# Four of 36 sampled taps: a gather from a table in DRAM in place of one-hot products

## The edit

For units 1 to 7, only the first 32 taps are sampled by one-hot products; the last four taps, all of the fourth group, come by indirect transfers. GpSimd adds the three bf16 parts of the fourth group's table to fp32 and makes integer row numbers; SyncE stores that table (1024 rows of 64 numbers) in DRAM. GpSimd then issues four indirect transfers per unit, each of 128 rows, into one of three landing buffers: those of units 1 to 3 ahead of its value products, and those of unit u+4 ahead of the value products of unit u. ScalarE copies a landed buffer to the samples in place of the fifth PSUM group, and VectorE's key product waits for that copy. Unit 0 keeps all 36 taps as before. Cut to its core:

```diff
+BY_PE = 32
...
+        LANDED = J - BY_PE
+        landed = sb("landed", [P, 3 * LANDED * SLOT])
+        table32 = sb("table32", [P, 2 * B * SLOT])
+        row_index = sb("row_index", [P, T * LANDED], mybir.dt.uint32)
+        row_float = sb("row_float", [P, T * LANDED])
+        table_d = nc.dram_tensor("last_group_table", (B * N, SLOT), F32).ap()
...
+        landing = lambda u: landed[:, u % 3 * LANDED * SLOT:(u % 3 + 1) * LANDED * SLOT]
...
-                    js = slice(part * J // PARTS, (part + 1) * J // PARTS)
+                        sp.wait_ge(s_gp, group_number(u - 2, part) + 1)
+                    js = slice(part * BY_PE // PARTS, (part + 1) * BY_PE // PARTS)
...
+                if u == 1:
+                    sp.wait_ge(g0.sem, g0["table32"])
+                    sp.dma_start(table_d.rearrange("(m p) n -> p m n", p=P),
+                                 table32[:].rearrange("p (m n) -> p m n", n=SLOT)).then_inc(d_table, 16)
...
+            pool_e.wait_ge(v0.sem, v0["index"])
+            for b in range(B):
+                of_image = lambda ap: ap.rearrange("p (b h j) -> p b h j", b=B, h=NH)[:, b]
+                ins = nc.gpsimd.tensor_scalar(of_image(row_float[:]), of_image(index[:])[:, :, BY_PE:], float(b * N), None, ALU.add)
+            ins.then_inc(g0.sem, g0.step("rowfloat"))
+            pool_e.wait_ge(g0.sem, g0["rowfloat"])
+            nc.gpsimd.tensor_copy(row_index[:], row_float[:]).then_inc(g0.sem, g0.step("rowindex"))
+            last_group = lambda part: tabv[:, :, part].rearrange("p q (b g) n -> p q b g n", g=G)[:, :, :, G - 1, :]
+            whole = table32[:].rearrange("p (b q n) -> p q b n", q=2, b=B)
+            pool_e.wait_ge(v0.sem, v0["low3"])
+            nc.gpsimd.tensor_tensor(out=whole, in0=last_group(1), in1=last_group(2), op=ALU.add)\
+                .then_inc(g0.sem, g0.step("table2"))
+            pool_e.wait_ge(g0.sem, g0["table2"])
+            nc.gpsimd.tensor_tensor(out=whole, in0=whole, in1=last_group(0), op=ALU.add)\
+                .then_inc(g0.sem, g0.step("table32"))
+
+            def gathers(u):
+
+                for j in range(LANDED):
+                    at = u * LANDED + j
+                    nc.gpsimd.indirect_dma_start(
+                        landing(u)[:, j * SLOT:(j + 1) * SLOT], None, table_d,
+                        bass.IndirectOffsetOnAxis(ap=row_index[:, at:at + 1], axis=0)).then_inc(d_landed[u - 1], 16)
+
+            pool_e.wait_ge(g0.sem, g0["rowindex"])
+            pool_e.wait_ge(d_table, 16)
+            for u in range(1, 4):
+                gathers(u)
             pool_e.wait_ge(v0.sem, v0["w4"])
             pool_e.wait_ge(a0.sem, a0["hat1"])
             for u in range(T - 2):
+                if u + 4 < T:
+                    pool_e.wait_ge(s_lc, u + 1)
+                    gathers(u + 4)
                 pool_e.wait_ge(v1.sem, v1[f"part{u}"])
                 values_product(nc.gpsimd, u, range(G - 1)).then_inc(s_pv, 1)
...
+            def landed_group(u):
+
+                b, at = u // NH, u % NH * J + BY_PE
+                act.wait_ge(d_landed[u - 1], 16 * LANDED)
+                nc.scalar.activation(gv[:, b % 2, :, at:at + LANDED, :],
+                                     landing(u).rearrange("p (s a d) -> p a s d", s=LANDED, a=2), ACT.Copy).then_inc(s_lc, 1)
...
-                for i in range(GRP):
+                for i in range(in_unit(u)):
                     sample_group(u, i)
...
+                if u:
+                    landed_group(u)
...
-                js = slice(half * J // 2, (half + 1) * J // 2)
+                js = slice(half * by_pe(u) // 2, (half + 1) * by_pe(u) // 2)
...
                     if q and half and u:
-                        js = slice(js.start, J - OWN)
+                        js = slice(js.start, BY_PE - OWN)
...
                 dve.wait_ge(s_ge, groups(u))
+                if u:
+                    dve.wait_ge(s_lc, u)
                 keys_product(nv, u).then_inc(v1.sem, v1.step(f"keys{u}"))
...
-                for i, (at, count) in enumerate(GROUPS):
-                    n = GRP * u + i
+                for i, (at, count) in enumerate(GROUPS[:in_unit(u)]):
+                    n = group_number(u, i)
```

More of the change, by code:

```diff
@@ L276, in hybrid @@
         g0 = Steps(sem("pool_steps"), "qkvpad qpad stackpad kvpad xpad rstd0 vdiag bnvar bninv sigma "
-                   + "foldz folda foldb"
+                   + "foldz folda foldb rowfloat rowindex table2 table32"
                    + " rstd1 rstd2 ones rstd30 rstd31 gated rstd40 rstd41 "
@@ L285, in hybrid @@
         d_ix = tuple(sem(f"index_loaded_{i}") for i in range(3))
+        d_table = sem("last_group_table_stored")
+        d_landed = [sem(f"landed_{u}") for u in range(1, T)]
+        s_lc = sem("landed_copied")
         s_bc = sem("index_spread")
@@ L407, in rep @@
             return ap.unsqueeze(len(ap.shape)).broadcast_to(list(ap.shape) + [n])
-        groups = lambda u: GRP * (u + 1)
+        in_unit = lambda u: GRP - (u > 0)
+        group_number = lambda u, i: GRP * min(u, 1) + (GRP - 1) * max(u - 1, 0) + i
+        groups = lambda u: group_number(u + 1, 0)
+        by_pe = lambda u: BY_PE if u else J
+        landing = lambda u: landed[:, u % 3 * LANDED * SLOT:(u % 3 + 1) * LANDED * SLOT]
         OWN = J // 4
@@ L512, in _ @@
                     if u >= 2:
-                        sp.wait_ge(s_gp, GRP * (u - 2) + part + 1)
-                    js = slice(part * J // PARTS, (part + 1) * J // PARTS)
+                        sp.wait_ge(s_gp, group_number(u - 2, part) + 1)
+                    js = slice(part * BY_PE // PARTS, (part + 1) * BY_PE // PARTS)
                     sp.dma_start(ixb[u % 3][:, js, :].rearrange("p j n -> p (j n)"),
-                                 rows_d[u * J:(u + 1) * J, :][js].rearrange("j n -> (j n)").unsqueeze(0).broadcast_to([P, J // PARTS * P]))\
+                                 rows_d[u * J:(u + 1) * J, :][js].rearrange("j n -> (j n)").unsqueeze(0).broadcast_to([P, BY_PE // PARTS * P]))\
                         .then_inc(d_ix[u % 3], 16)
+                if u == 1:
+                    sp.wait_ge(g0.sem, g0["table32"])
+                    sp.dma_start(table_d.rearrange("(m p) n -> p m n", p=P),
+                                 table32[:].rearrange("p (m n) -> p m n", n=SLOT)).then_inc(d_table, 16)
             sp.wait_ge(aw.sem, aw["ml"])
@@ L724, in sample_group @@
             def sample_group(u, i):
-                n, (at, count) = GRP * u + i, GROUPS[i]
+                n, (at, count) = group_number(u, i), GROUPS[i]
                 b, at = u // NH, u % NH * J + at
@@ L786, in distances @@
                     act.wait_ge(s_gp, groups(u - 2))
-                nc.scalar.activation(ohv[:, u % 2, 1, J - OWN:, :], ixb[u % 3][:, J - OWN:, :], ACT.Abs, bias=npidx[:])\
+                nc.scalar.activation(ohv[:, u % 2, 1, BY_PE - OWN:BY_PE, :], ixb[u % 3][:, BY_PE - OWN:BY_PE, :], ACT.Abs,
+                                     bias=npidx[:])\
                     .then_inc(s_oa, 1)
@@ L792, in own_one_hots @@
                 act.wait_ge(s_oa, u)
-                nc.scalar.activation(ohv[:, u % 2, 1, J - OWN:, :], ohv[:, u % 2, 1, J - OWN:, :], ACT.Relu,
+                own = ohv[:, u % 2, 1, BY_PE - OWN:BY_PE, :]
+                nc.scalar.activation(own, own, ACT.Relu,
                                      bias=pos1[:], scale=-1.0).then_inc(s_os, 1)
@@ L1716, in _ @@
                         slot = j - at
-                        if j == J - OWN and u:
+                        if j == BY_PE - OWN and u:
                             pe.wait_ge(s_os, u)
-                        if j in (0, J // 2):
+                        if j in (0, by_pe(u) // 2):
                             pe.wait_ge(s_oh, 2 * u + 1 + (j > 0))
```

## What the kernel has to compute

```python
def gather(iy, ix):
    valid = ((iy >= 0) & (iy < h) & (ix >= 0) & (ix < w)).astype(img.dtype)
    idx = (jnp.clip(iy, 0, h - 1) * w + jnp.clip(ix, 0, w - 1)).astype(jnp.int32)
    g = jax.vmap(lambda f, i: jnp.take(f, i, axis=1))(flat, idx.reshape(b, -1))
    return g.reshape(b, cg, K2, h, w) * valid[:, None]
...
out = gather(y0, x0) * (1 - wy_) * (1 - wx_) + gather(y0, x0 + 1) * (1 - wy_) * wx_ + gather(y0 + 1, x0) * wy_ * (1 - wx_) + gather(y0 + 1, x0 + 1) * wy_ * wx_
return out * mask[:, None]
...
attn = jax.nn.softmax(jnp.einsum('bgnc,bgckn->bgnk', qf, ks_), axis=-1)
out = jnp.einsum('bgnk,bgckn->bgnc', attn, vs_)
```

## Where the time went without the edit

| | |
|---|---|
| time, median of 3 runs | 210.81 us (209.54 to 221.89) |
| span of the profiled execution (first to last instruction) | 210.4 us |
| PE busy | 180.1 us (86%) |
| DVE busy | 154.0 us (73%) |
| ACT busy | 97.8 us (47%) |
| POOL busy | 39.3 us (19%) |
| one-hot products on PE, 1728 matmuls, 29.3 to 87 us | 52.6 us |
| one-hots on DVE, 24 instructions | 17.7 us |
| value products on POOL, 21 instructions | 16.2 us |

### Profiler output for the unedited kernel

How to read it: one execution, slowest core, us unless ns; L and a number is a source line. 1 busy time by engine, 2 the same in 40 slices (tenths; PEclk the granted TensorE clock), 3 DMA queues, 4 the chain that set the end, 5 groups by cost and what they waited for, 6 DMA issues and landing times.

```text
span 210.4 us, 6984 instructions
## 1 busy us (share of the span) xinstructions
PE 180.1 (86%) x3046; PEld 132.5 (63%) x3054; DVE 154.0 (73%) x347; ACT 97.8 (47%) x240; POOL 39.3 (19%) x57
## 2 busy tenths in 40 slices
PE   7799989998998999964898798598589969978994
PEld 2677669897897999621344684235236827646872
DVE  2789997989999999869777266596668757647201
ACT  2743998688787877611003260210768620016200
POOL 5970000021440440440100301233000000120000
PEclk9999999999999999999799999969965899999999
DMA  6930435555543520000142140000210081000000
GB/s 181 296 118 5 125 115 194 153 180 165 181 153 125 173 61 3 4 0 5 30 167 89 27 111 1 0 5 25 71 30 0 6 180 36 3 0 3 0 3 25
DMA packets 9203, 16.03 MB, mean 76 GB/s; under 512 B 2536, under 2 KB 3912, under 8 KB 9044
## 3 DMA queue, kind: packets, MB, share of 16 engines
q1 hardware_dynamic: 9028, 15.28, 24.0%
q10 hardware_dynamic: 144, 0.30, 0.4%
HBM read 15.15 MB, written 0.42 MB: 74 GB/s over the span
## 4 chain that ended last, share of the span: by engine, by line
PE 65%; DVE 17%; ACT 7%; issue 5%; POOL 2%; DMA 2%; POOLq 1%; DVEq 0%
PE ps L1550 63%; POOL rstd L583 2%; DMA cst<-in_cst 2%; ACT arena L646 1%; DVE att L1128 1%; DVE stu_fq L1453 1%; ACT onehot L845 1%; DVE arena L455 1%; ACT table L646 1%; ACT arena L866 1%; DVE onehot L1078 1%; ACT arena L730 1%; DVE arena L1534 1%; DVE arena L1058 1%; ACT onehot L787 1%
## 5 line engine op out<-in xcount | busy, mean ns | idle before, releaser
L1550 PE MATMUL ps<-table,onehot 128*128 128x64 bf16 x1728 | 52.6, 193 | 3.2 <-issue 1.9
L1550 PEld LDWEIGHTS ps<-table,onehot 128*128 128x128 bf16 x1728 | 51.3, 98 | 4.7 <-issue 4.2
L1550 PE MATMUL ps<-spare 128*128 128x512 bf16 x107 | 31.4, 423 | 9.3 <-DVE rexp L1369 2.3
L730 ACT ACTIVATE arena<-ps 128x512 f32<-128x512 f32 (+1 forms) x40 | 21.6, 552 | 12.5 <-PE ps L1550 12.3
L455 POOL TENSOR_TENSOR arena<-arena,w4p 128x288 f32<-128x288 f32 x21 | 16.2, 801 | 55.8 <-DVE arena L455 55.7
L1550 PEld LDWEIGHTS ps<-spare 128*128 128x128 bf16 x115 | 11.0, 108 | 23.4 <-issue 5.4
L583 POOL TENSOR_TENSOR rstd<-var_eps,cst 128x4 f32<-128x4 f32 (+2 forms) x9 | 8.8, 981 | 82.5 <-DVE var_eps L947 56.0
L1550 PE MATMUL ps<-arena 128*32 128x66 f32 (+6 forms) x388 | 22.1, 278 | 0.2 <-DVE arena L1330 0.2
L646 ACT ACTIVATE arena<-ps 128x512 f32<-128x512 f32 (+4 forms) x17 | 7.3, 465 | 31.2 <-PE ps L1550 25.5
L1550 PEld LDWEIGHTS ps<-arena 128*32 128x32 f32 (+3 forms) x388 | 18.3, 147 | 4.3 <-issue 1.6
L1078 DVE TENSOR_SCALAR onehot<-indexb,cst 128x2304 bf16<-128x2304 bf16 (+1 forms) x24 | 17.7, 772 | 0.0
(11 more groups left out here) (280 smaller groups left out, 307.3 us busy)
## 6 DMA issues: line engine op xcount, KB each, us to landing
indexb<-index_rows SPq DMA_DIRECT2D x20, 288.0 KB, 3.3
stu_fq<-index_rows SPq DMA_DIRECT2D x8, 288.0 KB, 3.4
arena<-in_toep SPq DMA_DIRECT2D x2, 514.0 KB, 5.9
l<-in_l SPq DMA_DIRECT2D x1, 646.5 KB
stu_fq<-in_stu SPq DMA_DIRECT2D x1, 560.0 KB, 3.7
onehot<-in_l3w SPq DMA_DIRECT2D x1, 512.0 KB
table<-stu_mixed SPq DMA_DIRECT2D x4, 128.0 KB, 2.4
l<-in_l SPq DMA_DIRECT2D x1, 384.0 KB, 6.7
```

The source lines that it names most:

```text
L730: nc.scalar.activation(gv[:, b % 2, :, at:at + count, :], ps[:, SB[n % len(SB)], 0:count * SLOT].rearrange("p (s a d) -> p a s d", s=count ...
L1550: return nc.tensor.matmul(out_ap, lhsT, rhs, start=start, stop=stop)
```

## Measured

New time over old: 1.0571, so slower.

The changed kernel takes 223.16 us (221.83 to 223.66, 4 runs), the one before 212.07 us in the runs now at hand; the ratio is 1.0571, with a 95% interval of 1.0522 to 1.0621. Some executions of a kernel fall into a slower state, and the ratios compare only the runs outside it, so that this one is not the quotient of the two medians. The profiled execution after spans 220.0 us against 210.4 us.

The account below looks back on a forecast made before the run. VectorE was taken to set the pace of the sampling stage, with GpSimd's idle time holding the gathers. 210.8 us - 3 (gain) + 1 (VectorE waiting for GpSimd) = 208.8 us, range 204.5 to 215.5.

Parts of the forecast that it names:

- VectorE sets the pace of the middle units: Sampling stage: 7.65 us between two key products of middle units, VectorE without an idle mark, TensorE's one-hot products 6.54 us.
- the narrow place: GpSimd's first value products, ended at 48.27, their sum starting at 54.24; sixteen gathers before them just fit at 1.1 us each.
- the estimate was 34: Head of the stage: the fp32 table is stored, and gathers can begin, at about 34 us.
- the price of a gather: GpSimd, per indirect transfer: taken as 1.1 to 1.2 us, with no row showing one.
- The loss: Where VectorE waits for GpSimd: about 1 us, added to the forecast time.
- the bound of 1.3 us per gather: GpSimd, idle 5.33 us per unit before value products: four gathers fit if each keeps it under about 1.3 us.
- The rival named in it: Gather of 1.5 us on GpSimd: first sum near 60.4, VectorE still 6 us, end near 214; slower by over 2%: 0.26.
- The gain: Sampling stage: 2.6 us from fewer one-hot blocks over seven units plus 0.5 us at the end, about 3 us.
- the 46 ns per block: VectorE's second-half one-hots: 27 taps' blocks in 1.24 us, 46 ns each; eight fewer blocks save 0.37 us per unit.
- The 0.5 us at the end: Last unit: VectorE's 0.52 us wait for the last samples, counted as 0.5 us gained from fewer TensorE matmuls.

## Looking back

### Why the prediction was wrong

The main cause of the slowdown: the four gathers per unit keep GpSimd for 6.6 us, its value products for another 2.3 us, and so GpSimd needs 8.9 us for a unit that took 7.65 us. VectorE waits for the late products 3.91 us once and 1.4 us in each of three later units, 8.1 us in all. With the gathers replaced by plain transfers from another queue, behind the index loads, the kernel took 1.005 times the time of the one before; with the gathers added to the kernel before, and their data read by nobody, 1.0709 times; the change itself is at 1.0571.

Point by point:

- That VectorE sets the pace of the middle units, and GpSimd's first value products are the narrow place, was right. The table's store ended where it was estimated: the first gather began at 34.72 us, the estimate was 34.
- The step that failed is the price of a gather, taken as 1.1 to 1.2 us without any row for it. A gather holds GpSimd for 0.94 us at best, and 0.30 us pass before the next: 1.24 us. The first sixteen took (57.38 - 34.72) / 16 = 1.42 us each, those of the next unit 6.57 / 4 = 1.64 us. The longer ones are those beside VectorE's work: in the changed kernel the three gathers with VectorE idle all along took 0.94 to 0.95 us, and each of the thirteen above 1 us ran beside a VectorE operation. The last gather of each of units 5 to 7 falls beside the key product, an operation with two inputs from SBUF, and lasts 2.24 us. At 1.24 us each, four gathers and 2.3 us of products would be 7.3 us, an estimate from these rows, and would still fit into a unit. The Trainium skill, page "SBUF — State Buffer", section "SBUF: two separate sides", says that VectorE and GpSimd share a pair of ports under an exclusive lock, which VectorE takes in a two-port mode, or with two inputs from SBUF against a GpSimd operation that reads SBUF. The same section of the Trainium skill says that GpSimd cannot write the descriptors of a transfer while VectorE runs in a two-port mode. The three rows of 2.24 us fit the lock only in part: a gather that began at 46.20 us, 0.02 us behind a key product, took 0.94 us. What exactly stretches a gather stays open.
- The loss was booked as about 1 us, once. The prediction itself had the bound of 1.3 us per gather for a unit to fit, and left out that any price above it costs in every unit that gathers. The rival named in it (a gather of 1.5 us, a first sum 6 us late, 214 us) was near the mechanism but too small for the same reason: the first wait was 3.91 us, not 6, but three more of 1.4 us followed, with a slower head ahead of them.
- The gain was put at 2.6 us (0.37 us of one-hots in each of seven units) and 0.5 us (the wait for the last samples). A unit limited by VectorE got 0.27 us shorter (7.38 us with plain transfers, against 7.65), not 0.37, because the 46 ns per block was a mean over whole instructions, part of which does not shrink with the blocks: two first-half one-hots of 0.75 us instead of 0.81, and 1.10 instead of 1.24 us for the second half, are 0.26 us for eight blocks, 33 ns each. Only units in which VectorE sets the pace can gain this; the first two key products waited for samples already in the kernel before (1.23 and 0.96 us).
- The 0.5 us at the end did not come at all. TensorE has 24 matmuls less, but behind its last product ScalarE now copies a full group (0.60 us) and then the landed taps (0.41 us), where before one short copy of 0.39 us stood. VectorE's wait there was 0.52 us before and is 0.55 us now.
- The head of the stage, where the table is made, was not priced. GpSimd's table sums stretch unit 0's one-hots from 3.00 to 4.80 us; without the sums they took 3.00 us again. The first key product came 1.59 us later in the changed kernel, but only 0.78 us later with the sums kept and plain transfers, one per unit, in place of the gathers. The rest stands beside a pause of TensorE of 1.04 us, with no wait that the profile shows, ahead of unit 0's last products. All four kernels here that issue gathers have this pause (1.04 to 1.39 us); the kernel before has 0.30 us there, and those with plain transfers alone have none. Why is not shown.

So with plain transfers in place of the gathers there was still nothing to win: that kernel lay 1.32 us behind at unit 3, with waits of 0.65 us for indices and 0.45 us for a landed copy besides the sums, and won 0.27 us in each of the next three units.

### What to carry to other kernels

An engine with idle time has room only if each new instruction, counted from its start to the start of the next, fits into it; price that before adding work, from a trace that has the operation, and multiply a shortfall by every unit in which it recurs. Work handed to an engine that runs in order also delays what that engine already did for others: look at who waits for it next. A shorter instruction pays only in the stretches where its engine is the one that sets the pace.

### What the runs showed of the hardware that was not expected

An indirect transfer of 128 rows of 256 bytes holds GpSimd for 0.94 us at the least and lands 3.7 us (median, 2.8 to 4.2) after its issue. The Trainium skill, page "Perfetto Trace Analysis", section "DMA Instruction — SWDGE (GPSIMD)", says that the recorded end of such an instruction is the end of writing descriptors and not of the data's arrival; 0.94 us against 3.7 us agrees.

VectorE is held up beside GpSimd too. In the kernel with half of the taps gathered, these are a small product on VectorE and GpSimd's value products, in two timelines:

```profile
51.40 2.56 DVE L1188 TENSOR_TENSOR dots<-dots,w 128x144 f32<-128x144 f32 x1
```

```profile
51.48 2.30 POOL L471 TENSOR_TENSOR arena<-arena,w4p 128x288 f32<-128x288 f32 x3
```

The product takes 0.30 us where no value products run beside it; here it ends 0.18 us behind them, after 2.56 us. The delay varies: in the kernel before, such a product beside value products took 0.60 us (at 47.01 us), in the changed kernel one took 1.12 us (at 87.62 us).

TensorE's clock fell where it waited. A row of the timeline after, and the stretches of 60 to 76 us in the kernel before and after (busy us of each engine, granted clock, DMA share, GB/s):

```profile
62.97 8.15 PE L1612 MATMUL ps<-table,onehot 128*128 128x64 bf16 x192 [3.95 <-DVE onehot L1138]
```

```profile
60.00:76.00 16.00, 14.75 (x491) 14.23 (x488) 15.90 (x27) 12.08 (x31) 4.62 (x6) 1.00 0.47 152
```

```profile
60.00:76.00 16.00, 12.91 (x367) 12.72 (x368) 14.53 (x24) 8.90 (x27) 13.98 (x13) 0.79 0.43 115
```

After a wait of 3.95 us, 192 matmuls took 8.15 us, where 216 took 6.54 us before; the mean granted clock of the stretch is 0.79 where it was 1.00 (2.4 GHz), and from 62 to 68 us it is 0.50, the lower of its two levels (1.2 GHz). VectorE's waits ahead of the value sums name GpSimd, and the key products of units 2 to 6 wait for nothing, so the lower clock is a consequence of the loss and not its cause.
